# A graph-network kernel: edge records joined ahead of the first layer, and that layer's lookups, masks and order

## The edit

In the counting phase ScalarE's queue loads the sources and the small attributes of all edges; VectorE and ScalarE join them to records of 32 words (4 attributes, a one, the pad mark, the two halves of the source, 16 attributes), which are stored to device memory; GpSimd waits for that store at the end of the phase. The one-hots of this phase stand in a ring of four batches. The first layer then reads one run of records per node and tile, and the 128 attributes in parts of 24 slots, issued ahead of the tile's last unit. The spread has two PSUM banks in turn, the weighted sum has one in place of two. A lookup is two products added in PSUM, so the select is half as wide; the high one-hots and the index of the places are made once for a tile. The transposes read the records in place and come behind the lookups. ScalarE's masks of the tile before stand between the units; finishing comes ahead of the next softmax, the attribute sums behind it, and the edge projection is taken up a tile later by VectorE. The rooms for rows, attributes and records are 67, 46 and 88 slots (60 rows and 25 attributes before), and `X` is allocated behind the first layer, after a barrier.

```diff
...
-PW = 12
+PW = 24
+REC = 32
+W_PAD, W_LO, W_HI = 5, 6, 7
...
+    K.Z = B.sb("records", [P, EC1, REC], ctx=K.setup)
...
+            link(nc.vector.memset(K.Z[:, :, 4:8], 0.0))
+            link(nc.vector.memset(K.Z[:, :, 4:5], 1.0))
+            link(nc.vector.memset(K.Z[:, :, 24:REC], 0.0))
...
+    HB, HR = 20, 4
...
+            ac.wait_ge(s_z, 1)
+            ac.wait_ge(s_x, 32)
+            with nc.allow_non_contiguous_dma(reason="last column of the edges"):
+                ac.dma_start(es[:, 0:EJ], A["src"][0:EJ * P].rearrange("(p j) -> p j", p=P)).then_inc(s_src, 16)
+                ac.dma_start(es[0:TAIL, EJ:EC1], A["src"][EJ * P:E].rearrange("(p j) -> p j", j=1)).then_inc(s_src, 16)
+                for to, a in ((e4, A["edge_attr_4"]), (e16, A["edge_attr_16"])):
+                    ac.dma_start(to[:, 0:EJ, :], a[0:EJ * P, :].rearrange("(p j) d -> p j d", p=P)).then_inc(s_ea, 16)
+                    ac.dma_start(to[0:TAIL, EJ:EC1, :], a[EJ * P:E, :].rearrange("(p j) d -> p j d", j=1)).then_inc(s_ea, 16)
+            ac.wait_ge(s_ea, 64)
+            nc.scalar.copy(K.Z[:, :, 8:24], e16[:, :, :])
+            nc.scalar.copy(K.Z[:, :, 0:4], e4[:, :, :]).then_inc(s_ra, 1)
+            ac.wait_ge(s_ra, 1)
+            ac.wait_ge(s_rv, 1)
+            ac.dma_start(K.rec[0:EJ * P, :].rearrange("(p j) w -> p j w", p=P), K.Z[:, 0:EJ, :]).then_inc(K.s_rec, 16)
+            ac.dma_start(K.rec[EJ * P:E, :].rearrange("(p j) w -> p j w", j=1), K.Z[0:TAIL, EJ:EC1, :]).then_inc(K.s_rec, 16)
             ac.wait_ge(s_ln, 1)
             steps(act, turn, keep)
 
...
-            for a, b in batches:
-                nc.vector.tensor_tensor(lo1[:, a:b, :], bc(dlo[:, a:b].unsqueeze(2), [P, b - a, P]),
+            for k, (a, b) in enumerate(batches):
+                if k >= HR:
+                    ve.wait_ge(s_use, k - HR + 1)
+                nc.vector.tensor_tensor(lo1[:, k % HR, 0:b - a, :], bc(dlo[:, a:b].unsqueeze(2), [P, b - a, P]),
                                         bc(K.iotab[:, :].unsqueeze(1), [P, b - a, P]), ALU.is_equal).then_inc(s_oh, 1)
 
             link(nc.vector.tensor_tensor(fall[:, :], ed[:, 0, :], ed[:, 1, :], ALU.is_gt))
             link(nc.vector.tensor_reduce(tot[:, 1:2], fall[:, :], AX.X, ALU.add))
+            ve.wait_ge(s_src, 32)
+            link(nc.vector.tensor_scalar(eh[:, 0, :], es[:, :], P - 1, None, ALU.bitwise_and))
+            link(nc.vector.tensor_scalar(eh[:, 1, :], es[:, :], 7, None, ALU.arith_shift_right))
+            nc.vector.tensor_copy(K.Z[:, :, W_LO], eh[:, 0, :])
+            nc.vector.tensor_copy(K.Z[:, :, W_HI], eh[:, 1, :]).then_inc(s_rv, 1)
...
-                    m = nc.tensor.matmul(pc, lo1[:, j, :], hi1[:, j, :], start=j == 0, stop=j == EC1 - 1)
-            m.then_inc(s_hist, 1)
+                    m = nc.tensor.matmul(pc, lo1[:, k % HR, j - a, :], hi1[:, j, :], start=j == 0, stop=j == EC1 - 1)
+                m.then_inc(s_use, 1)
...
             po.wait_ge(s_sc, 16 * TILES)
+            po.wait_ge(K.s_rec, 32)
...
-    ROOM = 60
+    ROOM, PROOM, RROOM = 67, 46, 88
...
-    pat, pneed = ring([n for _, _, n in PARTS], 25)
+    pat, pneed = ring([n for _, _, n in PARTS], PROOM)
+    rat, rneed = ring(SLOTS, RROOM)
...
+        fi = B.sb("first_index", [P, 1 + 2, TILES], I32, ph)
+        R = B.sb("runs", [P, RROOM, REC], F32, ph)
...
         pt = B.ps("meta_T", [P, 2, 2 * P], ph)
-        spread = B.ps("source_spread", [P, 4, P], ph)
-        look = B.ps("lookup", [P, 512], ph)[:, 0:2 * UMAX * TILES].rearrange("p (k a h) -> p k a h", k=UMAX, a=2)
-        acc = [B.ps("weighted", [P, 512], ph) for _ in range(2)]
+        spread = [B.ps("source_spread", [P, 4, P], ph) for _ in range(2)]
+        look = B.ps("lookup", [P, 512], ph)[:, 0:UMAX * TILES].rearrange("p (k h) -> p k h", k=UMAX)
+        acc = B.ps("weighted", [P, 512], ph)
...
-                n = SLOTS[t]
-                if t >= RT:
-                    po.wait_ge(s_lo, t - RT + 1)
-                    po.wait_ge(s_meta, TILE_UNITS[t - RT][-1] + 1)
-                for k, (to, of, w) in enumerate(((src, A["src"].rearrange("(x a) -> x a", a=1), 1),
-                                                 (a4, flat["edge_attr_4"], 4), (a16, flat["edge_attr_16"], 16))):
-                    nc.gpsimd.indirect_dma_start(
-                        out=to[:, t % RT, 0:n * w], out_offset=None, in_=of,
-                        in_offset=bass.IndirectOffsetOnAxis(ap=fi[:, k, t:t + 1], axis=0)).then_inc(s_run[t % RT], 16)
+                free = max(rneed[t], t - RT)
+                if free >= 0:
+                    po.wait_ge(s_lo, free + 1)
+                    po.wait_ge(s_pt, TILE_UNITS[free][-1] + 1)
+                nc.gpsimd.indirect_dma_start(
+                    out=R[:, rat[t]:rat[t] + SLOTS[t], :].rearrange("p k w -> p (k w)"), out_offset=None, in_=runs_of,
+                    in_offset=bass.IndirectOffsetOnAxis(ap=fi[:, 0, t:t + 1], axis=0)).then_inc(s_run[t % RT], 16)
...
                 if before >= 0:
                     po.wait_ge(s_agg, before + 1)
                 nc.gpsimd.indirect_dma_start(
-                    out=attr[:, pat[i] * D:(pat[i] + n) * D], out_offset=None, in_=flat["edge_attr_128"],
-                    in_offset=bass.IndirectOffsetOnAxis(ap=fi[:, 3 + k // PW, t:t + 1], axis=0)).then_inc(s_at4[i % 4], 16)
+                    out=attr[:, pat[i] * D:(pat[i] + n) * D], out_offset=None, in_=attributes_of,
+                    in_offset=bass.IndirectOffsetOnAxis(ap=fi[:, 1 + k // PW, t:t + 1], axis=0)).then_inc(s_at4[i % 4], 16)
...
-                parts = list(TILE_PARTS[t])
...
-                    if parts:
-                        attributes(parts.pop(0))
+                    if u == TILE_UNITS[t][-2]:
+                        for i in TILE_PARTS[t]:
+                            attributes(i)
...
-                nc.vector.scalar_tensor_tensor(out=raw[:, o:o + n], in0=src[:, t % RT, 0:n], scalar=1.0,
-                                               in1=mask[:, o:o + n], op0=ALU.add, op1=ALU.mult).then_inc(s_idx, 1)
+                e = R[:, rat[t]:rat[t] + n, :]
+                link(nc.vector.tensor_scalar(full[:, 0:n], e[:, :, W_HI], float(P), 1.0, ALU.mult, ALU.add))
+                link(nc.vector.tensor_tensor(full[:, 0:n], full[:, 0:n], e[:, :, W_LO], ALU.add))
+                nc.vector.tensor_tensor(raw[:, o:o + n], full[:, 0:n], mask[:, o:o + n], ALU.mult).then_inc(s_idx, 1)
                 if t >= 2:
                     ve.wait_ge(s_lk, TILE_UNITS[t - 2][-1] + 1)
-                link(nc.vector.tensor_scalar(half[:, 0, 0:n], src[:, t % RT, 0:n], P - 1, None, ALU.bitwise_and))
-                link(nc.vector.tensor_scalar(half[:, 1, 0:n], src[:, t % RT, 0:n], 7, None, ALU.arith_shift_right))
-                link(nc.vector.tensor_copy(slo[:, t % 2, 0:n], half[:, 0, 0:n]))
-                nc.vector.tensor_copy(shi[:, t % 2, 0:n], half[:, 1, 0:n]).then_inc(s_lo, 1)
+                nc.vector.tensor_copy(slo[:, t % 2, 0:n], e[:, :, W_LO])
+                nc.vector.tensor_copy(shi[:, t % 2, 0:n], e[:, :, W_HI])
+                nc.vector.tensor_scalar(e[:, :, W_PAD], mask[:, o:o + n], 0.0, None, ALU.is_equal).then_inc(s_lo, 1)
 
             def places(t):
 
                 def onehots(u):
                     _, f0, n, groups = UNITS[u]
-                    k = f0 - OFF[t]
-                    if u >= 2:
-                        ve.wait_ge(s_pt, u - 1)
-                    nc.vector.tensor_scalar(meta[:, u % 2, 0:n, 5], mask[:, f0:f0 + n], 0.0, None,
-                                            ALU.is_equal).then_inc(s_pad, 1)
                     if u >= 2:
                         ve.wait_ge(s_lk, u - 1)
                     for g0, gn, gi in groups:
                         ve.wait_ge(s_sp, gi + 1)
-                        nc.vector.tensor_scalar(OT[:, u % 2, g0 - f0:g0 - f0 + gn, :], spread[:, 0:gn, :], K.part[:, 0:1],
+                        nc.vector.tensor_scalar(OT[:, u % 2, g0 - f0:g0 - f0 + gn, :], spread[gi % 2][:, 0:gn, :], K.part[:, 0:1],
                                                 None, ALU.is_equal).then_inc(s_oh, 1)
 
                 def select(u):
                     _, f0, n, _ = UNITS[u]
                     k = f0 - OFF[t]
-                    link(nc.vector.tensor_tensor(sh[:, 0:n, :], bc(shi[:, t % 2, k:k + n].unsqueeze(2), [P, n, TILES]),
-                                                 bc(K.iotab[:, 0:TILES].unsqueeze(1), [P, n, TILES]), ALU.is_equal))
                     ve.wait_ge(s_lk, u + 1)
-                    link(nc.vector.tensor_tensor(ss[:, 0:n, :, :], look[:, 0:n, :, :],
-                                                 bc(sh[:, 0:n, :].unsqueeze(2), [P, n, 2, TILES]), ALU.mult))
+                    link(nc.vector.tensor_tensor(ss[:, 0:n, :], look[:, 0:n, :], sh[:, k:k + n, :], ALU.mult))
                     ve.sem_inc(s_sel, 1)
```

(169 more changed lines are left out.)

6 lines of the change are left out of this document (2 added, 4 removed).

## The program it belongs to

```python
def first_layer(x, edge_index, W, att_src, att_dst, bias, gamma, beta):
    loop = arange(n)                                  # self edges are added
    src, dst = concat([edge_index[0], loop]), concat([edge_index[1], loop])
    h = einsum('nd,hdf->nhf', x, W)
    a_src, a_dst = einsum('nhf,hf->nh', h, att_src), einsum('nhf,hf->nh', h, att_dst)
    alpha = leaky_relu(a_src[src] + a_dst[dst], 0.2)
    alpha = exp(alpha - segment_max(alpha, dst)[dst])
    alpha = alpha / (segment_sum(alpha, dst)[dst] + 1e-16)
    out = segment_sum(h[src] * alpha[:, :, None], dst) + bias
    return (out - out.mean(0)) / sqrt(out.var(0) + 1e-5) * gamma + beta

h = maximum(layernorm(x), 0)
x = x + first_layer(h, edge_index, ...)
h = maximum(layernorm(x), 0)       # needs segment_sum(edge_attr_128 @ We + be, dst)
x = x + second_layer(h, edge_index, edge_attr_128, ...)
h = maximum(layernorm(x), 0)       # two edge convolutions and an attention, with edge_attr_4
x = x + third_layer(h, src, dst, edge_attr_4, ...)
h = maximum(layernorm(x), 0)
x = x + segment_sum((h @ W3)[src] * (edge_attr_16 @ edge_w), dst) + b3
```

## The kernel as it stood

| | before |
|---|---|
| median of three runs | 3888.18 us (3884.16 to 3888.33) |
| profiled execution | 3884.82 us |
| its span | 3880.4 us |
| busy: GpSimd (POOL) | 2590.6 us, 67% |
| busy: VectorE (DVE) | 2145.7 us, 55% |
| busy: TensorE (PE) | 1796.0 us, 46% |
| busy: ScalarE (ACT) | 613.4 us, 16% |
| mean DMA rate | 66 GB/s |

### One profiled run, no edit

The page is one execution under the profiler, slowest core; times in us unless marked ns, Lnnn a source line. Parts: engine busy times, 40 slices in busy tenths (PEclk is TensorE's granted clock), DMA queues, the critical chain, the costliest instruction groups (busy, mean ns, idle before and its releaser), DMA issues. The chain is left out here.

```text
span 3880.4 us, 23897 instructions
## 1 busy us (share of the span) xinstructions
PE 1796.0 (46%) x6337; PEld 1025.0 (26%) x6338; DVE 2145.7 (55%) x4405; ACT 613.4 (16%) x1634; POOL 2590.6 (67%) x2732
## 2 busy tenths in 40 slices
PE   0234441444211011677676776776343345544553
PEld 0222221222100000443454453454222223221221
DVE  5657663666432233686687676887664678111111
ACT  0122221222100000222233232222000001000000
POOL 0267755775477777677775777774777674777776
PEclk9856655666555555787888888787666666676776
DMA  2133324333122322122321222321334332122321
GB/s 53 53 93 85 96 68 71 88 89 82 45 56 55 55 55 54 49 56 55 51 56 42 54 60 56 56 60 49 106 104 102 92 108 71 51 53 52 53 53 44
DMA packets 139461, 255.13 MB, mean 66 GB/s; under 512 B 51672, under 2 KB 83907, under 8 KB 139322
## 3 DMA queue, kind: packets, MB, share of 16 engines
q0 software_dynamic: 98960, 233.47, 25.3%
q1 hardware_dynamic: 40362, 20.09, 2.0%
HBM read 236.81 MB, written 16.55 MB: 65 GB/s over the span
## 5 line engine op out<-in xcount | busy, mean ns | idle before, releaser
L1284 POOL DMA_INDIRECT rows<-convolution_rows,sources x850 | 816.4, 960 | 310.2 <-issue 257.5
L154 POOL DMA_INDIRECT rows<-second_rows,sources x425 | 401.4, 945 | 205.4 <-issue 129.2
L154 POOL DMA_INDIRECT rows<-attention_rows,sources x425 | 402.9, 948 | 185.0 <-issue 128.6
L706 POOL DMA_INDIRECT rows<-first_rows,source_rows x425 | 402.0, 946 | 182.0 <-issue 128.0
L154 POOL DMA_INDIRECT rows<-last_rows,sources x425 | 401.3, 944 | 170.6 <-issue 129.2
L1784 DVE TENSOR_TENSOR rows<-rows,edge_weights 128x1024 f32<-128x1024 f32 (+6 forms) x65 | 66.7, 1026 | 443.9 <-DMA rows<-last_rows,sources 443.9
L1310 PE MATMUL node<-one_over_count,messages 128*128 128x128 f32 x1700 | 272.9, 337 | 55.7 <-ACT messages L1368 55.7
L1297 PE MATMUL message<-conv_edge_w,meta_T 128*128 128x512 f32 (+3 forms) x468 | 257.6, 636 | 85.7 <-DVE messages L1437 79.0
L1144 DVE TENSOR_REDUCE acc<-rows 128x128 f32<-128x1792 f32 (+15 forms) x25 | 94.8, 3792 | 360.3 <-DMA rows<-second_rows,sources 360.3
L1310 PEld LDWEIGHTS node<-one_over_count,messages 128*128 128x128 f32 x1700 | 268.8, 252 | 78.0 <-ACT messages L1368 73.3
L1755 PE MATMUL edge_weights<-L_edge_w,meta_T 128*128 128x512 f32 (+3 forms) x234 | 160.0, 822 | 243.2 <-DVE rows L1784 240.2
(11 more groups left out here) (382 smaller groups left out, 3688.9 us busy)
## 6 DMA issues: line engine op xcount, KB each, us to landing
rows<-convolution_rows,sources POOLq DMA_INDIRECT x850, 2.5
rows<-first_rows,source_rows POOLq DMA_INDIRECT x425, 2.6
rows<-second_rows,sources POOLq DMA_INDIRECT x425, 2.5
rows<-attention_rows,sources POOLq DMA_INDIRECT x425, 2.8
rows<-last_rows,sources POOLq DMA_INDIRECT x425, 2.5
convolution_rows<-new_rows SPq DMA_DIRECT2D x50, 64.0 KB, 1.6
attention_rows<-new_rows SPq DMA_DIRECT2D x25, 128.0 KB
own_projection<-x_by_degree SPq DMA_DIRECT2D x1, 1700.0 KB, 9.3
```

Of the source, the lines that this page charges most:

```text
L154: nc.gpsimd.indirect_dma_start(out=G[:, at[t] + f - OFF[t], 0:width], out_offset=None, in_=table, in_offset=bass.IndirectOffsetOnAxis(ap=K ...
L706: nc.gpsimd.indirect_dma_start(out=G[:, at[t] + f - OFF[t], :], out_offset=None, in_=K.t0, in_offset=bass.IndirectOffsetOnAxis(ap=raw[:, f ...
L1284: nc.gpsimd.indirect_dma_start(out=G[:, uat[u] + k, :], out_offset=None, in_=K.tb[i], in_offset=bass.IndirectOffsetOnAxis(ap=K.idx[:, f0 + ...
```

## Expected

The prediction took GpSimd's issuing to bound the first layer. Its terms, -90 issues, -20 waits, +10 new waits and +8 elsewhere, summed to -92 us, giving 3,796 us, range 3,768 to 3,838.

## Measured

The edit saved 2.5% of the run time.

The change made the kernel faster: 3791.73 us (median of four runs, 3788.71 to 3794.69) against 3887.74 (four runs too), a ratio of 0.9754 with a 95% interval of 0.974 to 0.9768, which is 96.0 us. The predicted time was 3,796 us. The profiled execution took 3794.69 us, with a span of 3793.1. In the two later sessions of the experiments the kernel before had medians of 3885.03 and 3884.29 us, so a difference between kernels of different sessions can be off by some 3 us.

What follows compares the result with a forecast made beforehand.

Steps and rivals of the forecast that it cites:

- 90 us of issues: GpSimd, first layer: 548 indirect transfers become 476, saving 72 x 1.247 = 90 us of issuing.
- 20 of its waits saved: GpSimd, first layer: the 54.0 us of waiting for weighted sums shrink by 15 to 30, entered as -20.
- 10 of new waits: First layer: some 10 us of new waits, with VectorE expected just under GpSimd's pace.
- 8 in other places: Outside the layer's loop: counting-phase passes about 2.5 us, barrier and later first gather some 5; entered as +8.
- what lets VectorE keep up: First layer: half of select and sum (32.4 and 32.1 us) goes; two banks and early lookups cut 130.7 of spread waits.
- VectorE just under GpSimd's pace: First layer: VectorE must keep up and stays just under GpSimd's pace, with some 10 us of new waits.
- VectorE busy 69.7 of 100 us: First layer before the change, 300 to 400 us: VectorE's busy time while GpSimd made 81 issues without a pause.
- The waits for rows: GpSimd, first layer: 67 rows hold the tiles of 41 and 24 slots together, helping cut waits by 15 to 30 us.
- The counting phase and the ends: Four VectorE passes cost about 2.5 us, the record store should hide, barrier and later first gather add some 5.
- barrier and first gather: After the first layer: a barrier and the second layer's later first gather add some 5 us.

## Afterwards

### Why the prediction was right in its sum and wrong in two of its reasons

The kernel went from 3887.7 to 3791.7 us (0.9754 of before, interval 0.974 to 0.9768); 3,796 was forecast, as 90 us of issues saved on GpSimd, 20 of its waits saved, 10 of new waits and 8 in other places.

**The main cause is two limits that stood side by side and were both lowered.** With GpSimd's issues cut from 548 to 476 but the old loop of the other engines, the kernel took 3880.9 us (0.9989 of before); with the new loop but 72 idle transfers that bring the issues back to 548, 3861.5 us (0.9938). Alone, the halves are worth some 4 and 24 us; together they gave 96. In the first layer each engine's work for a tile waits on the other's of a tile before, so the time of a tile is that of the slower. For the tiles of 15, 14 and 14 slots late in the layer, GpSimd had 20, 19 and 19 issues, 24.9, 23.7 and 23.7 us at 1.247 each, and took 25.0, 23.7 and 23.7; the old loop, once GpSimd was freed from three of these issues, took 26.1, 25.9 and 24.4 us for them, while the changed kernel took 21.2, 20.0 and 20.0, exactly its 17, 16 and 16 issues. With the old loop GpSimd's part of the layer still got 33.9 us shorter, but the other engines finished further behind it, and the second layer's first gather came 26.2 us later after GpSimd's last one in this layer.

**The 90 us of issues: right as GpSimd's own sum.** From its first issue of the layer to the last it took 639.2 us in place of 736.6; 89.8 of the 97.4 are the 72 issues and 8.2 the waits. An issue cost the same whatever it moved: 0.949 us busy for a row gather of 528 bytes a node, 0.942 for an attribute read of up to 12 KB a node, 0.952 for an idle read of 64 bytes. The Trainium skill, Perfetto Trace Analysis, section 'What "DMA-bound" means', says that the window which the profiler shows on the issuing engine is the generation of descriptors and not the movement of data. The trace agrees: the median time to landing was 2.6 us for the row gathers and 5.7 for the attribute reads, at the same busy time.

**The step that failed: what lets VectorE keep up.** The prediction counted on two banks for the spread, lookups half as wide and lookups ahead of the transposes. With these three undone, and everything else as changed, the kernel took 3800.6 us: 9 us slower, no more. The terms were small, too: the select and its sum went from 64.5 to 41.9 us, a third less and not half, and VectorE's waiting for spreads only from 130.7 to 112.5 (with the three undone it was 95.6). What carries the loop is the masks between the units and the order. The prediction named the order only for GpSimd's waits, and the masks not at all. With the whole old loop the kernel took 3880.9 us; the one with 3800.6 has the same single spread bank, wide lookups and early transposes, but the new masks and order and one bank for the weighted sum; these are worth the 80 us between the two.

How they do it shows in the changed kernel with ScalarE's masks again in one piece behind the units, the attribute sums again ahead of the softmax and the edge projection in the same tile: it took 3949.6 us, 158 more and slower than before the change. There VectorE waited 178.5 us for masked attributes. Of that, 58.1 is one wait for GpSimd to bring the widest tile, where the changed kernel waits 53.4 for its rows; the rest comes tile by tile, 5.10 us in one of them, while ScalarE masked that tile's 16 slots in 4.76. In the changed kernel no attribute sum waits, since the masks run while the units are looked up. And the attribute sum, 3.4 us for 15 slots, now runs behind the softmax, while TensorE makes the weighted sum (6.04 us for one tile); with the old order VectorE had nothing to do then, and its waiting for spreads rose to 171.8 us. How the 158 us divide between masks, sums and edge projection was not tried apart, and this kernel is no plain sum of parts: with the whole old loop, two banks for the weighted sum and finishing last among it, it was 89 us.

Why the gain does not come by halves shows in VectorE, too. With the old loop and 476 issues its busy time in the layer was 412.0 us where it had been 464.4, but a turn of its loop hardly got shorter: two turns in a row that took 28.1 and 27.8 us before the change took 26.4 and 28.2. Its work became less, but it went on waiting for its neighbours, 132.0 us for spreads where it had been 130.7.

**VectorE just under GpSimd's pace: right, but by little.** These are VectorE's first operations of three tiles in a row after the change:

```profile
319.20 0.23 DVE L755 TENSOR_SCALAR mask<-iota,first_edge 128x17 f32<-128x17 f32 x1
342.12 0.23 DVE L755 TENSOR_SCALAR mask<-iota,first_edge 128x18 f32<-128x18 f32 x1
365.83 0.23 DVE L755 TENSOR_SCALAR mask<-iota,first_edge 128x19 f32<-128x19 f32 x1
```

In each of the two turns VectorE prepares the sources of the tile named, looks up one of 17 slots and weighs the rows of the tile before that. The turns take 22.9 and 23.7 us, where GpSimd's 19 issues for a tile of 17 slots take 23.7. Before the change the same turns took 28.1 and 27.8 us, and GpSimd's 22 issues for such a tile 27.4: VectorE was no faster than GpSimd then. "VectorE busy 69.7 of 100 us" had read like 30% to spare. It was not: the rest were for the most part its waits for TensorE and ScalarE inside the same loop (130.7 us for spreads, 83.4 for masks).

**The waits for rows: the size held by luck, the reason did not.** The prediction had the tiles of 41 and 24 slots side by side in 67 rows. With a row each for the node itself, 42 and 25 would fit. But the rows are placed in a ring, one tile behind the other, which puts the smaller at rows 22 to 46 and the wider at 0 to 41, over it, so the wait for its weighted sum stayed, at 24.95 us. What went is another wait of nearly the same length, the 25.16 us of the tile behind, whose 23 rows now lie beside the widest; before the change it had waited for the widest tile's sum. With 60 rows the kernel took 3816.7 us, 25.0 more; with the smaller tile moved to row 42, 3766.6 us, 25.2 less. New waits were 21 us where 10 were forecast, the largest 12.8 for the first attribute sum of the widest tile, in whose room the next tile's attributes go. Waits fell by 8 in all, 10 had been the net.

**The counting phase and the ends: right in sum.** The four passes over 391 columns took from 127.41 to 128.97 us, 1.6 where 2.5 were forecast, and the layer's first issue came 1.5 us later. The store of the records stayed hidden: it went out at 129.2 us and landed 16.2 us later, long before the last scatter at 192. The other end cost more than the 5 us forecast for barrier and first gather: 7.6 us from the last row gather to the second layer's first. Most of it is VectorE, which came out further behind and began its last operation of this layer 30.0 us after the last gather in place of 23.4.

### What to carry to other kernels

An engine that never pauses is a limit, but it need not be the only one: before pricing what is taken off it, add up, for one turn of the loop, the next engine's busy time and the waits that are not for the first engine, and see how close that comes. Here it was 24 to 26 us a tile against 24 to 25, so the two halves of the change alone gave 4 and 24 us of the 96; where two limits stand that close, both have to move, and a test that undoes one half at a time shows it. In such a loop look for work that one engine does while its neighbour has nothing to do, here masks between lookups and a sum beside the product; moving such work was worth 80 us here, a second spread bank and narrower lookups 9. And read where a ring of rows really puts its tiles: the room for the tiles of 41 and 24 slots was there and not used, and moving one of them gave another 25 us.

### What the runs showed of the hardware

An indirect transfer cost GpSimd 1.25 us of issue whether it moved 64 bytes or 12 KB a node: 72 idle reads of 16 words took 68.5 us busy and 21.9 between them, 1.256 each. So joining the three run reads of a tile into one that moves more (128 bytes an edge in place of 84) made none of GpSimd's issues dearer. It was paid once, ahead of the layer: in the passes of VectorE (1.6 us) and in the store of the records, 6,240 KB in 16.2 us, with nothing waiting for it. The Trainium skill, DMA: Bandwidth & Descriptors, section "Anatomy of one DMA — SWDGE (gpsimd) path", gives for a transfer that GpSimd issues a fit of about 2.0 us and the bytes over 436 GB/s. Carried over to this store, which ScalarE's queue issued, that is an estimate of some 16.7 us for 6,240 KB. The trace's 16.2 is close to it.
